# One load for eight expert numbers, and ScalarE weighs the expert rows that three norms fetch

### What is the reference?

```python
x = x + _L0_xattn_ref(_layernorm(x), ctx, ...)   # 8 experts, 2 per token
x = x + _L0_ffn_ref(_layernorm(x), ...)          # 8 experts, 2 per token, 2 shared
x = x + _L1_xattn_ref(_layernorm(x), ctx, ...)   # attention, 16 heads
x = x + _L1_ffn_ref(_layernorm(x), ...)          # 8 experts, 2 per token
x = x + _L2_xattn_ref(_layernorm(x), ctx, ...)   # attention
x = x + _L2_ffn_ref(_layernorm(x), ...)          # one fp8 matrix
x = x + _L3_xattn_ref(_layernorm(x), ctx, ...)   # attention
x = x + _L3_ffn_ref(_layernorm(x), ...)          # 32 experts, 4 per token, 1 shared
```

```python
h = silu(einsum('nd,ehd->neh', flat, gate_w)) * einsum('nd,ehd->neh', flat, up_w)
expert_out = einsum('neh,edh->ned', h, down_w)
out = (expert_out taken at topk_idx * topk_scores).sum(axis=1)
out = out + silu(flat @ sgate_w.T) * (flat @ sup_w.T) @ sdown_w.T
```

### Which lines change?

Two places are edited.

In the last expert phase TensorE loads the numbers of eight tiles with one instruction into eight registers, after the first product of every eighth tile (24 loads for 192 tiles instead of 192). The two register instructions that followed each load and asserted its bounds are left out.

In the norms that fetch rows the weighing goes to ScalarE and the adding stays on VectorE. `weigh_rows` multiplies the eight 128x128 pieces of a fetched chunk by their gates in place and signals once per chunk. `add_rows` then adds whole chunks: for a pair of chunks two adds of the first rows and two of the second rows, each 128x512, where an add of the second rows waits for the chunk's first. `n_got` has four slots instead of two, each with a semaphore of its own, and a slot's next fetch waits for the second add of the chunk that was in it.

```diff
-def add_rows(k, dve, got, brought, weighed, c, count):
-
+def weigh_rows(k, act, got, brought, weighed, c, count):
+
+    act.wait_ge(brought.sem, brought.done(c // FETCHED))
     for m in range(TPC * count):
         j, t = divmod(m, TPC)
-        n, i = c * TPC * count + m, c * TPC + t
-        if m == 0:
-            dve.wait_ge(brought.sem, brought.done(c // 2))
-        if j > 0:
-            dve.wait_ge(weighed.sem, weighed.done(n - TPC))
-        dve.scalar_tensor_tensor(k.X[:, cols(i, D)], got[:, t, cols(j, D)], k.gates[:, j, i:i + 1],
-                                 k.X[:, cols(i, D)], ALU.mult, ALU.add).then_inc(weighed.sem, 1)
+        i = c * TPC + t
+        last = act.activation(got[:, t, cols(j, D)], got[:, t, cols(j, D)], ACT.Copy, scale=k.gates[:, j, i:i + 1])
+    last.then_inc(weighed.sem, 1)
+
+
+def add_rows(k, dve, got, weighed, added, chunks, count):
+
+    for j in range(count):
+        for u, c in chunks:
+            x = k.X[:, cols(c)].rearrange("p (t d) -> p t d", d=D)
+            if j == 0:
+                dve.wait_ge(weighed.sem, weighed.done(c))
+            else:
+                dve.wait_ge(added.sem, added.done((c // 2) * 2 * count + 2 * (j - 1) + c % 2))
+            dve.tensor_tensor(x, x, got[:, c % FETCHED, :, cols(j, D)], ALU.add).then_inc(added.sem, 1)
+
+
+FETCHED = 4
...
-                    for c in range(chunks_here):
-                        if c >= 2:
-                            sp.wait_ge(weighed.sem, weighed.done((c - 1) * TPC * routed - 1))
-                        sp.dma_start(got[:, c % 2], returned_rows(k, c, routed)).then_inc(brought[c % 2].sem, 16)
+                for c in range(chunks_here * bool(routed)):
+                    v = c % FETCHED
+                    if c >= FETCHED:
+                        sp.wait_ge(added.sem, added.done(all_added(c - FETCHED)))
+                    sp.dma_start(got[:, v], returned_rows(k, c, routed)).then_inc(brought[v].sem, 16)
...
+            for c in range(chunks_here * bool(routed)):
+                weigh_rows(k, act, got[:, c % FETCHED], brought[c % FETCHED], weighed, c, routed)
...
-            def expert_number(n):
-                expert[n] = pe.value_load(k.expert_of[0:1, n:n + 1], min_val=0, max_val=E - 1)
+            def expert_numbers(n):
+
+                if n % TOGETHER == 0 and n < 2 * NT:
+                    _, numbers = nc.values_load_multi_w_load_instructions(
+                        k.expert_of[0:1, n:n + TOGETHER], (mybir.EngineType.PE,), min_val=0, max_val=E - 1,
+                        skip_runtime_bounds_check_because="VectorE limits them to 0 to E - 1")
+                    expert.update(zip(range(n, n + TOGETHER), numbers))
...
-                    if (n + 1) % NT:
-                        expert_number(n + 1)
+                    expert_numbers(n + 1)
```

More of the change, by code:

```diff
@@ L235, in returned_rows @@
     return k.out_rows[c * CH * count:(c + 1) * CH * count].rearrange("(t p j) d -> p t (j d)", p=D, j=count)
-def add_rows(k, dve, got, brought, weighed, c, count):
+def weigh_rows(k, act, got, brought, weighed, c, count):
+    act.wait_ge(brought.sem, brought.done(c // FETCHED))
     for m in range(TPC * count):
         j, t = divmod(m, TPC)
-        n, i = c * TPC * count + m, c * TPC + t
-        if m == 0:
-            dve.wait_ge(brought.sem, brought.done(c // 2))
-        if j > 0:
-            dve.wait_ge(weighed.sem, weighed.done(n - TPC))
-        dve.scalar_tensor_tensor(k.X[:, cols(i, D)], got[:, t, cols(j, D)], k.gates[:, j, i:i + 1],
-                                 k.X[:, cols(i, D)], ALU.mult, ALU.add).then_inc(weighed.sem, 1)
+        i = c * TPC + t
[11 more added lines that the diff above has]
+FETCHED = 4
+FETCHES = ("brought0", "brought1", "x_in0", "x_in1")
 def norm_phase(k, name, add_y=False, routed=0, add_xn=False, router=None, quant=None, rows=False, columns=True, send=0, top=0, arrives=None, pairs=PAIRS):
@@ L261, in norm_phase @@
         ystage = k.sb(f"{name}_ystage", [128, 2, CH], F32, here) if add_y else None
-        got = k.sb(f"{name}_got", [128, 2, TPC, routed * D], F32, here) if routed else None
+        got = k.sb(f"{name}_got", [128, FETCHED, TPC, routed * D], F32, here) if routed else None
         bst = k.sb(f"{name}_bst", [128, 2, TPC, 6], F32, here)
@@ L275, in norm_phase @@
         returned = k.counter("returned", chunks_here * add_y)
-        added = k.counter("added", chunks_here * add_y)
-        brought = [k.counter(f"brought{u}", pairs, 16) if routed else None for u in range(2)]
-        weighed = k.counter("row_weighed", tiles_here * routed)
+        brought = [k.counter(f"{s}", chunks_here // FETCHED, 16, slots=0) for s in FETCHES] if routed else None
+        weighed = k.counter("row_weighed", chunks_here * bool(routed))
+        added = k.counter("added", chunks_here * (routed or add_y))
         stats = k.counter("stats", chunks_here)
@@ L315, in norm_phase, with all_added @@
         block = here.enter_context(nc.Block())
+        def all_added(c):
+            return (c // 2) * 2 * routed + 2 * (routed - 1) + c % 2
         def normal(u, t, c):
@@ L333, in _ @@
                     sp.dma_start(bq[:], b_dram).then_inc(loaded.sem, 16)
-                if routed:
-                    for u in range(2):
-                        sp.nop().then_inc(brought[u].sem, brought[u].credit)
-                    for c in range(chunks_here):
-                        if c >= 2:
-                            sp.wait_ge(weighed.sem, weighed.done((c - 1) * TPC * routed - 1))
-                        sp.dma_start(got[:, c % 2], returned_rows(k, c, routed)).then_inc(brought[c % 2].sem, 16)
+                for c in range(chunks_here * bool(routed)):
[3 more added lines that the diff above has]
+                    sp.dma_start(got[:, v], returned_rows(k, c, routed)).then_inc(brought[v].sem, 16)
                 if n_loads:
@@ L345, in _ @@
         def _(act):
-            for s in (staged, rooted, taken, rounded) + (() if quant else (high,)):
+            for s in (staged, rooted, taken, rounded, weighed) + (() if quant else (high,)):
                 act.nop().then_inc(s.sem, s.credit)
@@ L441, in _ @@
         def _(dve):
-            for s in (added, weighed, stats, merged, kept_mv, var_eps, inverted, normed, low, kept, wquant) + \
+            for s in (added, stats, merged, kept_mv, var_eps, inverted, normed, low, kept, wquant) + \
                     ((high,) if quant else ()):
@@ L461, in _ @@
                         dve.tensor_tensor(k.X[:, cols(c)], k.X[:, cols(c)], psa[u][:], ALU.add).then_inc(added.sem, 1)
-                for u, c in chunks:
-                    add_rows(k, dve, got[:, u] if routed else None, brought[u], weighed, c, routed)
+                if routed:
+                    add_rows(k, dve, got, weighed, added, chunks, routed)
                 for u, c in chunks:
@@ L467, in _ @@
                     if routed:
-                        dve.wait_ge(weighed.sem, weighed.done((c + 1) * TPC * routed - 1))
+                        dve.wait_ge(added.sem, added.done(all_added(c)))
                     dve.wait_ge(merged.sem, merged.free(c))
@@ L1201, in gated_phase @@
     PARTS = HALF
+    TOGETHER = 8
     with ExitStack() as here:
@@ L1507, in _ @@
             pe.wait_ge(res_in.sem, res_in.done(1))
-            expert_number(0)
+            expert_numbers(0)
             tile_steps(0, NT, one)
-            expert_number(NT)
             tile_steps(NT, 2 * NT, one)
```

### Where does the old version spend its time?

The page is one execution under the profiler, slowest core; times in us unless marked ns, Lnnn a source line. Parts: engine busy times, 40 slices in busy tenths (PEclk is TensorE's granted clock), DMA queues, the critical chain, the costliest instruction groups (busy, mean ns, idle before and its releaser), DMA issues. The chain is left out here.

```text
span 2305.4 us, 39708 instructions
## 1 busy us (share of the span) xinstructions
PE 1601.7 (69%) x10654; PEld 1262.7 (55%) x10654; DVE 1159.9 (50%) x3504; ACT 967.2 (42%) x2134; POOL 832.6 (36%) x994
## 2 busy tenths in 40 slices
PE   3049914999924888640793699748999248888882
PEld 2049913889913777530693377534777235555561
DVE  6112256542265777640224766684566674334463
ACT  0014412743314778510341566535666124454540
POOL 1755514855514111027452100003221077605446
PEclk9999965999956999855897799958999559999996
DMA  4748721237622333112322354103342223434422
GB/s 168 295 122 233 216 82 51 72 95 219 193 81 81 87 90 90 27 33 85 95 81 84 102 150 134 30 1 106 93 119 56 91 88 99 139 93 126 123 86 62
DMA packets 208639, 246.44 MB, mean 107 GB/s; under 512 B 34560, under 2 KB 166928, under 8 KB 207312
## 3 DMA queue, kind: packets, MB, share of 16 engines
q1 hardware_dynamic: 187088, 199.20, 30.3%
q0 software_dynamic: 21376, 45.13, 5.9%
HBM read 150.12 MB, written 94.10 MB: 106 GB/s over the span
## 5 line engine op out<-in xcount | busy, mean ns | idle before, releaser
L973 POOL DMA_INDIRECT out_rows<-m_yr,ids x220 | 211.3, 960 | 236.2 <-DVE ids L1157 188.3
L1100 ACT ACTIVATE m_hf<-m_psu,m_b 128x256 f32<-128x256 f32 x284 | 116.7, 470 | 346.4 <-PE m_psu L1042 346.4
L563 POOL DMA_INDIRECT in_rows<-Y,sent_to x192 | 204.2, 1064 | 128.3 <-issue 56.7
L1055 PEld LDWEIGHTS m_psy<-m_raw,m_hf 128*128 128x128 f32 x1760 | 213.4, 192 | 5.5
L2784 DVE TENSOR_REDUCE a_mx<-a_pss 128x4 f32<-128x512 f32 x256 | 170.1, 686 | 87.0 <-PE a_pss L2593 86.9
L1055 PE MATMUL m_psy<-m_raw,m_hf 128*128 128x128 f32 x1760 | 213.8, 275 | 0.0
L1042 PE MATMUL m_psu<-m_xt,m_raw 128*128 128x256 f32 x880 | 212.0, 385 | 2.2 <-DVE m_xt L1146 1.2
L1390 POOL DMA_INDIRECT m_got<-out_rows,sent_to x128 | 124.0, 969 | 169.5 <-DMA out_rows<-m_yr 92.8
L1029 PE MATMUL m_pst<-ident,select 128*128 128x128 f32 x220 | 43.2, 279 | 186.7 <-DMA select<-in_rows 184.9
L1042 PEld LDWEIGHTS m_psu<-m_xt,m_raw 128*128 128x128 f32 x880 | 161.2, 193 | 20.8 <-issue 3.1
L2722 ACT ACTIVATE Y<-a_psx 128x512 f32<-128x512 f32 x256 | 151.2, 597 | 38.9 <-PE a_psx L2609 27.7
(11 more groups left out here) (350 smaller groups left out, 3620.9 us busy)
## 6 DMA issues: line engine op xcount, KB each, us to landing
m_raw<-in_L0f_w SPq DMA_DIRECT2D x41, 512.0 KB, 3.7
m_raw<-in_L0x_w SPq DMA_DIRECT2D x39, 512.0 KB
a_ring<-mov_rows SPq DMA_DIRECT2D x576, 32.0 KB
a_stat<-stat_rows SPq DMA_DIRECT2D x72, 256.0 KB, 4.2
select<-in_rows SPq DMA_DIRECT2D x110, 136.0 KB
n_got<-out_rows SPq DMA_DIRECT2D x24, 512.0 KB, 4.0
m_xr<-in_rows SPq DMA_DIRECT2D x96, 128.0 KB
out_rows<-m_yr SPq DMA_DIRECT2D x96, 128.0 KB, 1.9
```

The costliest lines, as they stand in the source:

```text
L563: pool.indirect_dma_start(k.in_rows[:], bass.IndirectOffsetOnAxis(ap=k.sent_to[:, j, i:i + 1], axis=0), rows[:, i], None).then_inc(sem, 16)
L973: pool.indirect_dma_start(k.out_rows[:], bass.IndirectOffsetOnAxis(ap=k.ids[:, n:n + 1], axis=0), yr[:, b % OUT, i], None).then_inc(y_out[ ...
L1055: last = pe.matmul(psy[b % 2][:, D * i:D * i + D], hf[:, b % 2, f * B + D * i:f * B + D * i + D], raw[:, v, UP + f * D:UP + f * D + D], st ...
L1100: last = act.activation(hf[:, b % 2, part], psu[b % 2][:, part], func, bias=b1[:, v, f:f + 1])
```

### How long did it take before?

| what | value |
|---|---|
| median of 3 runs | 2309.89 us (2307.71 to 2336.45) |
| profiled execution | 2307.17 us, of which the span of the trace is 2305.4 us |
| PE busy | 69% of the span |
| DVE busy | 50% |
| ACT busy | 42% |
| POOL busy | 36% |

### What happened to the run time?

The edit saved 3.3% of the run time.

| what | before | after |
|---|---|---|
| median | 2311.61 us (4 runs, 2307.71 to 2336.45) | 2237.51 us (4 runs, 2229.09 to 2257.08) |
| ratio | | 0.967, 95% interval 0.9573 to 0.9766 |
| profiled execution | 2307.17 us (span 2305.4) | 2243.64 us (span 2241.9) |
| last expert phase, to its end | 490.3 us | 415.9 us (-74.4) |
| the three norms together | 180.7 us | 173.9 us (-6.8) |

The kernel is faster, and the forecast of 2231 us is 6.5 us under the median. Between the two profiles the edited phases gained 81.2 us, 5.7 more than was forecast; the medians lie 74.1 us apart. If the edited phases gained as much in the runs without a profile, other phases took some 7 us back there. Phases are taken here, and in all that follows, between the drains with which VectorE reaches the barriers.

What follows compares the result with a forecast made beforehand. It took TensorE's sequencer, held up by loads, to bound the tile steps and VectorE the norms. From 2307.2 us, -68 in the last expert phase and -7.5 in the norms gave 2231 us, range 2208 to 2270.

Steps and rivals of the forecast that it cites:

- rival A: Whole kernel: the forecast as summed, 2231 us, with ends at 2210 and 2260 us; chance 0.72.
- The load costs about 0.4 us of each step: Last expert phase: TensorE's sequencer sets the pace, and the load takes about 0.4 us of each 1.452 us step.
- rival C: Last expert phase: a load of eight numbers costs eight loads, 50 us are given back, total 2281 us; chance 0.08.
- The step of 1.04 us: Last expert phase: a loop of 2.08 us over two steps sets 1.04 us a step, saving 75 us.
- Rival B: Tile steps: the loop is longer than its pieces, the step stays at 1.25 us, total 2269 us; chance 0.10.
- Loads left over: Last expert phase: the 24 remaining loads cost 0.3 us each on the path, 7 us.
- Rival E: Tile steps stay as they were, the load hidden by TensorE's queue; total 2300 us; chance 0.05.
- Norms: Three norms: ScalarE at 0.30 us a piece becomes the bound by a little; -2.5 us each, -7.5 us together.
- Tail: Second half's first gather to the end: 88 us of gathers, set by GpSimd's issue, only move forward.

Runs made afterwards that it cites:

- e3: Changed kernel with one number a load instead of eight, still without the check: last expert phase 417.2 us, 1.058 us a step.
- e5: Changed kernel with the check left on for each of the eight loaded numbers: last expert phase 500.3 us, 1.487 us a step.
- e4: Changed kernel with VectorE copying the older tile's `m_ht` before making the younger's `m_hrow`: last expert phase 393.2 us, median 2209.07 us, ratio 0.9546 to the kernel before.
- e7: Changed kernel with VectorE copying the older tile's `m_ht` before making the younger's `m_hrow`, and one unchecked number a load: last expert phase 417.8 us.
- e9: Changed kernel with ScalarE weighing only the first of each token's two rows: norms shorter by 2.8, 2.6 and 2.9 us.
- e8: Changed kernel with two fetch slots in the norms instead of four: norms 80.9, 70.4 and 69.2 us, longer by 15.6, 15.5 and 15.6.
- e2: Kernel before with only the norms changed, last expert phase as before: ratio 0.9965, median 2303.66 us against 2311.96.
- e10: Changed kernel with VectorE copying `m_ht` before making `m_hrow`, and sixteen unchecked numbers a load: last expert phase 393.6 us, median 2208.80 us.

### Why was the prediction right, and where it was not?

**The sum.** Forecast -76 us, of it -68 in the phase and -7.5 in the norms; measured -74.4 and -6.8 between the two profiles, -74.1 between the medians. The outcome lies in rival A's range. Within the phase two terms were off and partly made up for each other: steps of 1.00 us instead of 1.04 are worth 83 us instead of 75, and the loads left over take 10 us instead of 7. That the total came within 6.5 us is in part luck, since phases that nobody edited seem to have taken back some 7 us between the medians. One end is added up wrongly: A's 2260 takes +4 us for the norms, the end of a single one; three make +12 and 2268, still inside the range.

**"The load costs about 0.4 us of each step" is the step that failed.** The place was right, the instruction was not. The earlier trace rows show the load (0.31 us) and a register instruction (0.15 us) of the same line, and the 0.44 us between L1486 and L1494 in the earlier trace rows stand where neither is there; the prediction gave the whole difference to the load and let the check go "without a successor", at no price. e3 and e5 part them: leaving out the check alone is worth 73 us, and loading together adds 1.3, which is not told from nothing. The step that the 0.4 us were read from is no ordinary one either: its load took 0.61 us, and L1486 to L1494, 0.88 us there, is 0.77 in the median of all. On the sequencer the account closes: from the load's start to the next wait it took 0.405 + 0.370 us before (means of 192) and 0.317 + 0.074 in e3, 0.384 us less, and the loads' mean distance fell by 0.380 (1.446 to 1.066). 0.30 of it is the check; 0.09 is that the loads themselves last longer in the mean before, with more of them near 0.6 us. Why those were slower, no run tells.

The sum came out all the same because the change drops the check together with the loads, and the step that is left, which the prediction worked out from the loop, does not depend on which of the two had cost it. For the prediction that is luck: it had no reason to think that the check mattered. Had the check stayed on the eight numbers, the phase would have lasted 84 us longer (e5): that is rival C's outcome, each number paid for, and more, though by the check and not by the load.

**The step of 1.04 us.** Measured 1.00 in steps without a load: the loop over `m_curved`, `m_hrow` and `m_ht` is 2.00 us long and not 2.08, since `m_ht` ends 1.43 us behind the first product and not 1.50. That it bounds is shown by e4, which takes `m_hrow` out of it and reaches TensorE's own 0.876 us. What the prediction did not see is that a single unchecked load in each step sets nearly the same pace (1.05 us in e3 and e7). Rival B (1.25 us) is out.

**Loads left over: 24 at 0.3 us.** In the changed kernel eight steps take 8.42 us in the median, 7 at 1.00 and one of 1.42: 0.42 us a load, 10 us in all instead of 7. The load of eight lasts 0.59 us, and that does not fit behind the first product's 0.43.

**Rival E, loads hidden by the queue.** For the load alone its outcome nearly came true (e3), for the change it did not. Advanced Engine Details and Errata in the Trainium skill, sections "Sequencer Loop" and "Engine Queue Depths", has other engine instructions read and queued while a control instruction executes. The trace differs: the sequencer took up its next wait only when load and check had ended, and in e5 TensorE stood idle for 2.55 us behind one product, so of a queue as deep as the page gives it (64) no run here shows a use. What the load hides behind is the product that had gone out already: the sequencer comes to the load just ahead of the first product's start (2002.54 and 2002.56 us in one step of the kernel before), and 0.43 us of product cover 0.36 us, not 0.65. Even a single load hides only while something else sets the pace: in e7 it costs 0.18 us a step (1.052 against 0.876).

**Norms.** -2.5, -2.1 and -2.2 us against -2.5 each. The prices were right: 0.295 us a piece (0.30 forecast), 2.49 us for four adds (2.56), 28.0 us to the variance (28). So was the bound: ScalarE by a little (e9). e8 shows what the prediction named only in passing, that four slots carry it. ScalarE: Activation LUTs, "Rules for kernel authors", in the Trainium skill sends products to VectorE; here VectorE was the bound and ScalarE idle, and e2 measures the move against that rule as a gain of 7 us, 0.35%.

**Tail.** It "only moves forward": 88.0 us before, 87.0 after.

### What carries over to other kernels?

Two instructions that always come together have one price in a trace: before a term is put on one of them, look for a row in which they stand apart, or make one. A value read into a register is cheap while the engine has work queued that lasts longer than the read and another loop sets the pace, as in e3; where nothing else does, it is paid for in each step, as in e7. A check of that value behind it is sequencer time of the same size (0.29 us against 0.30), and dropping it (where the program limits the value elsewhere) can be the whole gain. When a bound is removed, test the next one at once: an exchange of two instructions on an engine that was never the bound gave 23 us behind a first gain of 74, and nothing ahead of it.

### What did the hardware show that was not expected?

- A load into TensorE's registers took 0.30 us for one number, 0.59 for eight and 1.15 for sixteen: 0.04 us for each further number up to eight, 0.07 beyond.
- A check costs the sequencer 0.29 us, of which only 0.16 are shown as instructions (0.146 and 0.018).
- In e5 TensorE pauses for 2.4 to 2.55 us at each load but the first. The granted clock fell to its lower level behind 21 of these 23 pauses, at once or up to 1.5 us later, and stayed at the higher one behind two. In the tile steps of e4 and e10 it stayed there throughout, with pauses of up to 0.4 and 0.9 us.
- The attention phase of layer 3 is the same code in all these kernels, and lasted 232.4 to 257.5 us in twelve profiles. Near its start TensorE pauses three times, 3.4, 1.7 and 1.4 us in the changed kernel (3.3, 1.7 and 1.4 before). Windows behind the second and the third pause, of the changed kernel and then of the kernel before:

```profile
1597.00:1611.00 14.00, 13.77 (x88) 10.15 (x88) 5.25 (x14) 6.13 (x12) 2.52 (x5) 0.51 0.15 42
1611.00:1618.00 7.00, 5.29 (x43) 3.72 (x42) 2.92 (x7) 6.57 (x8) 0.88 (x3) 0.99 0.14 44
1618.00:1652.00 34.00, 34.00 (x211) 25.67 (x212) 12.85 (x30) 13.74 (x27) 4.88 (x11) 0.50 0.28 73
```

```profile
1601.10:1607.90 6.80, 6.80 (x43) 4.73 (x35) 1.59 (x4) 2.63 (x6) 0.47 (x2) 0.50 0.22 53
1608.00:1618.00 10.00, 8.30 (x83) 6.25 (x86) 5.68 (x14) 8.72 (x12) 3.48 (x6) 1.00 0.18 54
1618.20:1625.00 6.80, 6.80 (x47) 4.82 (x37) 2.37 (x5) 2.90 (x7) 1.02 (x3) 0.50 0.38 122
```

Behind the same pauses the clock of 0.50 lasted 14 and 34 us in one execution and 6.8 and 6.8 us in the other, with TensorE busy nearly throughout. That is where the 15.9 us of the first table come from: counted from the phase's start, the same product stands 3.2 us later than before at 1604 us of the changed kernel, 16.7 us at 1653 us, and 16.3 to 16.7 us from there on. It is also why the experiments are read by phase. What decides how long it lasts was not tried and stays open.
